# The shared expert's tiles moved into the attention loop, routed rows fetched by number, and the final sum as a stage of its own

### What does this kernel compute?

```python
# k = v = ctx, q = layernorm(x); per batch b, head h, channels i, j of the head, length l = 512
kv  = einsum('bhil,bhjl->bijhl', k, v)
y   = causal_convolution(kv, ssm_kernel[h])            # by FFT in the reference
out = einsum('bijhl,bhil->bjhl', y + kv * D[h], q)
x   = x + out
z   = layernorm(x)                                     # 4096 rows of 512
scores = softmax(z @ gate_w); topk_w, topk_idx = top_k(scores, 2)
g      = silu(einsum('td,edh->teh', z, w_gate)) * einsum('td,edh->teh', z, w_up)   # e: 8, h: 352
routed = einsum('teh,ehd,te->td', g, w_down, comb)     # comb holds topk_w at topk_idx
shared = silu(z @ sw_gate) * (z @ sw_up) @ sw_down     # width 2 * 352
out    = x + routed + shared
```

### What was edited?

Half a shared tile now rides in each step of the attention loop, twelve steps behind its head, so that 16 of the 32 shared tiles (32 halves) are made there; the last halves run after the last head, beside the router. The other 16 run in a second stage, where the routed weights are split. The hidden values of a shared tile are no longer scaled and kept in two float16 parts, but in two float32r parts, as are the shared down weights. Where the row sums of attention were made by 28 matmuls a head, VectorE adds twice and TensorE transposes four blocks. The two normalizations and the squares go from VectorE to ScalarE; several buffers that were double are single now. The second stage no longer copies rows into a sorted array: it scatters 8-byte pairs (row number, weight) into a slot table, and the routed stage gathers its rows by number with an indirect DMA. The sum of x, shared and routed results is a stage of its own without matmuls.

The order of work on each engine in the loop, before and after:

```diff
-            run_skewed(pe, H, [(2, convolve((0, 1))), (0, turn_c), (6, turn_normed), (7, route_logits), (2, convolve((2, 3))),
-                               (1, q_stage), (3, sum_terms)])
+            run_skewed(pe, H, [(2, convolve((0,))), tiles(pe, gate), tiles(pe, shared.up), (2, convolve((1,))), (6, turn_normed),
+                               (2, convolve((2,))), (0, turn_c), tiles(pe, shared.turn_h), (2, convolve((3,))), (1, turn_q),
+                               tiles(pe, shared.down), (3, turn_sums), (7, route_logits),
+                               at_step(H + 10, lambda: router.count(pe))], peeled=7)
...
-            run_skewed(act, H, [(0, backwards), (1, high), (0, extend_k), beside(act, split.high),
-                                (6, keep_turned), (1, extend_q)], peeled=5)
+            run_skewed(act, H, [tiles(act, shared.swish), (1, norm_q), (0, backwards), (6, high_turned), (1, high), (0, extend_k),
+                                tiles(act, shared.high), (1, extend_q), (0, squares), (5, norm_x2), at_step(3, gate_high),
+                                beside(act, split.high), at_step(H + 8, lambda: router.exponents(act))], peeled=7)
...
-            run_skewed(dve, H, [(8, keep_logits), (1, products), beside(dve, split.scale_of), (2, weigh((0, 1))),
-                                (4, add_x), (0, read_x), (4, read_x2), (1, norm_q), (5, norm_x2), (2, weigh((2, 3))),
-                                (7, low_turned), beside(dve, split.peaks_of), beside(dve, split.low_of)], peeled=5)
+            run_skewed(dve, H, [(1, products), (1, shift_of(0, q_rstd, q_done, q_shift)), (4, add_x), (8, keep_logits),
+                                at_step(H + 9, lambda: router.choose(dve)), at_step(H + 11, lambda: router.place(dve)),
+                                at_step(0, gate_peak), at_step(3, gate_scale), at_step(4, gate_low),
+                                (2, weigh((0,))), (0, read_x), tiles(dve, shared.hidden), (3, add_quarters), (2, weigh((1,))),
+                                beside(dve, split.scale_of), (3, add_last), (5, shift_of(1, n_rstd, xn_done, n_shift)),
+                                (4, read_x2), at_step(H + 8, route), tiles(dve, shared.low), (2, weigh((2,))), (6, low_turned),
+                                (2, weigh((3,))), tiles(dve, shared.result), beside(dve, split.peaks_of),
+                                beside(dve, split.low_of), at_step(H + 10, keep_pairs)], peeled=7)
...
-                                 (5, rstd_of(1, n_moments, n_eps, n_rstd)), (1, low), (2, add_halves((0, 1))),
-                                 (2, add_halves((2, 3)))], peeled=5)
+                                 (0, rstd_of(0, q_moments, q_eps, q_rstd)), (2, add_halves((0,))), (1, low),
+                                 (2, add_halves((1, 2, 3))), (4, rstd_of(1, n_moments, n_eps, n_rstd))], peeled=7)
```

The sums, and the shared tile's new steps (`tiles` gives a step the lag of 12):

```diff
-            def sum_terms(pair, u):
...
-                    for k in range(terms):
-                        mm = pe.matmul(ps_sum[:, lb * P:(lb + 1) * P], halves[:, u, lb, k, :], ident[:, :],
-                                       start=(k == 0), stop=(k == terms - 1))
+            def turn_sums(pair, u):
+                n = no(pair, u)
...
+                turn(ps_out, lambda lb: red[:, lb, :]).then_inc(summed, 1)
+            def add_quarters(pair, u):
+                n = no(pair, u)
+                dve.wait_ge(halves_done, LB * n + LB)
+                dve.tensor_tensor(quarters[:, :, :, :], halves[:, :, 0:2, :], halves[:, :, 2:4, :], ALU.add)\
+                   .then_inc(quarters_done, 1)
+    def gate(self, pe, pair, u):
+        if u == 0:
+            pe.wait_ge(self.x_loaded, 16 * pair + 16)
+
+        pe.wait_ge(self.hT_done, self.no(pair, u))
+        self.project(pe, pair, u, 0, self.ps_g[u % self.R], self.gate_done)
+
+    def up(self, pe, pair, u):
+
+        pe.wait_ge(self.y_done, self.no(pair, u) + 1)
+        self.project(pe, pair, u, 1, self.ps_u[u % self.R], self.up_done)
+    def down(self, pe, pair, u):
+        b, F, FB = u % self.R, self.s["F"], self.s["FB"]
+        _, _, down_hi, down_lo = self.parts
+        pe.wait_ge(self.hT_done, self.no(pair, u) + self.R)
+        for fb in range(FB):
+            n = min(P, F - fb * P)
+            for k, (h, w) in enumerate(((self.hT_hi, down_hi), (self.hT_hi, down_lo), (self.hT_lo, down_hi))):
+                mm = pe.matmul(self.ps_u[b][:, :], h[0:n, u % self.HR, fb, :], w[0:n, u, fb, :],
+                               start=(fb == 0 and k == 0), stop=(fb == FB - 1 and k == 2))
+        mm.then_inc(self.down_done, 1)
```

The routed rows, and the sum:

```diff
-                    sp.dma_start(x[:, w, :], rows[bass.ds((unroll * turn + w) * P, P), :]).then_inc(loaded[w], 16)
+                pool.tensor_copy(row_at[:, u, :], slot_row[:, bass.ds(2 * pair + u, 1)]).then_inc(row_done, 1)
+                pool.wait_ge(row_done, n)
+                pass_waits(pool, s)
+                pool.indirect_dma_start(out=x[:, u, :], out_offset=None, in_=xn_dram[:, :],
+                                        in_offset=bass.IndirectOffsetOnAxis(ap=row_at[:, u, :], axis=0)).then_inc(loaded[u], 16)
...
+def combine(nc, s, x2_dram, y_dram, slots, tops, out):
...
+        @block.gpsimd
+        def _(pool):
+            for t in range(TILES):
+                if t >= SL:
+                    pool.wait_ge(out_done, t - SL + 1)
+                for k in range(2):
+                    pool.indirect_dma_start(out=g[:, t % SL, k, :], out_offset=None, in_=y_dram[:, :],
+                                            in_offset=bass.IndirectOffsetOnAxis(ap=slots[:, k, t:t + 1], axis=0))\
+                        .then_inc(g_loaded[t % SL], 16)
```

More of the change, by code:

```diff
@@ L2 @@
+import math
 from contextlib import ExitStack
@@ L119, in views @@
         gu_hi, gu_lo, down_hi, down_lo = self.parts
+        raw = self.raw[slot]
         if kind < 2:
             at = slice(kind * F, (kind + 1) * F)
[L122 to L128, removed]
@@ L157, in peaks_of @@
[L157 to L167, removed]
@@ L169, in scale_of @@
[L169 to L179, removed]
@@ new lines, in views, with pieces, scaled, loads_until @@
+        return [(raw[:, 0:FB - 1, :],) + tuple(a[:, e, 0:FB - 1, :] for a in (down_hi, down_lo)),
+                (raw[0:last, FB - 1, :],) + tuple(a[0:last, e, FB - 1, :] for a in (down_hi, down_lo))]
+    def pieces(self, what, step):
+        return [(e, kind, 3 * e + kind, (2 if self.plain_down else 3) * e + kind) for e, kind in self.piece_at(what, step)]
+    def scaled(self, kind):
+        return not (self.plain_down and kind == 2)
+    def loads_until(self, n):
+        return 16 * sum(2 if m % 3 == 2 else 1 for m in range(n + 1) if m % self.slots == n % self.slots)
@@ new lines, in high @@
+    def high(self, act, step):
+        for e, kind, n, m in self.pieces("high", step):
+            i = n % self.slots
+            if self.scaled(kind):
+                act.wait_ge(self.scale_done, m + 1)
+            else:
+                act.wait_ge(self.loaded[i], self.loads_until(n))
+            for raw, hi, _ in self.views(kind, e, i):
+                if self.scaled(kind):
+                    last = act.activation(hi, raw, ACT.Copy, scale=self.scale[0:raw.shape[0], i, :])
+                else:
+                    last = act.activation(hi, raw, ACT.Copy)
+            last.then_inc(self.hi_done, 1)
@@ L186, in low_of @@
+    def low_of(self, dve, step):
+        for e, kind, n, m in self.pieces("low", step):
+            i = n % self.slots
+            dve.wait_ge(self.hi_done, n + 1)
+            for raw, hi, lo in self.views(kind, e, i):
+                if self.scaled(kind):
+                    last = dve.scalar_tensor_tensor(lo, raw, self.scale[0:raw.shape[0], i, :], hi, ALU.mult, ALU.subtract)
+                else:
+                    last = dve.tensor_tensor(lo, raw, hi.bitcast(F32), ALU.subtract)
             last.then_inc(self.lo_done, 1)
@@ L249, in __init__ @@
         self.goes_on = sb("goes_on", [P, E, TILES])
-        self.totals = sb("totals", [P, E, TILES])
-        self.sums = sb("sums", [P, E, TILES])
+        self.totals = room(E, TILES)
+        self.sums = room(E, TILES)
         self.starts = sb("starts", [P, TILES])
[L253 to L259, removed]
+        self.full = room(E, TILES)
+        self.tiles_of = room(E)
+        self.ends = room(E)
+        self.base = room(E)
+        self.row = room(TILES, E)
+        self.picked = room(TILES, E)
+        self.slot_f = room(2, TILES)
         self.tile_no = sb("tile_no", [P, NT])
-        self.passed = sb("passed", [P, NT, E - 1])
-        self.passed_n = sb("passed_n", [P, NT])
+        self.passed = room(NT, E - 1)
+        self.passed_n = room(NT)
         self.drawn = sem("drawn")
@@ L367, in attention, with fused @@
+def fused(nc, s, x, ctx_in, gate_w, kpad, x2_dram, xn_dram, xT_dram, table, slots, tops, pairs, tile_expert, ident,
+          shared_sources, shared_parts, shared_scales):
```

(155 more changed lines are left out.)

915 lines of the change are left out of this document (503 added, 412 removed).

### Where does the old version spend its time?

The page is one execution under the profiler, slowest core; times in us unless marked ns, Lnnn a source line. Parts: engine busy times, 40 slices in busy tenths (PEclk is TensorE's granted clock), DMA queues, the critical chain, the costliest instruction groups (busy, mean ns, idle before and its releaser), DMA issues. The chain is left out here.

```text
span 1600.7 us, 31862 instructions
## 1 busy us (share of the span) xinstructions
PE 1349.1 (84%) x9052; PEld 1004.4 (63%) x9053; DVE 1063.9 (66%) x2140; ACT 561.9 (35%) x989; POOL 666.3 (42%) x566
## 2 busy tenths in 40 slices
PE   1666788898888894379999998799999999997897
PEld 1666788898888894245555554466666666664454
DVE  2887899899999894566776666344444444443687
ACT  2122233333333321133343343244444444443222
POOL 3766699889999992123333332000000000000563
PEclk9787899899998997589999999899999999999899
DMA  4233456556565552445555655222222222222997
GB/s 142 84 116 85 120 151 168 140 159 169 139 165 155 156 138 91 141 151 193 192 192 194 192 195 173 67 84 87 79 85 85 79 87 84 79 88 74 304 319 246
DMA packets 110212, 225.78 MB, mean 141 GB/s; under 512 B 13664, under 2 KB 13664, under 8 KB 110176
## 3 DMA queue, kind: packets, MB, share of 16 engines
q1 hardware_dynamic: 94016, 170.16, 35.6%
q0 software_dynamic: 16160, 55.19, 10.2%
HBM read 130.76 MB, written 94.54 MB: 141 GB/s over the span
## 5 line engine op out<-in xcount | busy, mean ns | idle before, releaser
L598 PE MATMUL a_ps_y<-a_kv_hi,a_toep_hi 128*128 128x288 f32 x640 | 217.4, 340 | 102.1 <-DVE a_prods L794 52.9
L994 POOL DMA_INDIRECT l_g<-y_sorted,slots x64 | 64.3, 1005 | 526.8 <-POOLq L823 485.8
L1015 PE MATMUL e_ps_gu<-gu_hi,e_xT 128*128 x1152 | 282.3, 314 | 0.0
L598 PE MATMUL a_ps_y<-a_kv_lo,a_toep_hi 128*128 128x288 f32 x640 | 209.5, 327 | 0.0
L598 PEld LDWEIGHTS a_ps_y<-a_kv_hi,a_toep_hi 128*128 128x128 f32 x640 | 140.8, 220 | 109.5 <-issue 97.3
L598 PE MATMUL a_ps_y<-a_kv_hi,a_toep_lo 128*128 128x288 f32 x640 | 209.0, 326 | 0.0
L1015 PE MATMUL s_ps_gu<-shared_gu_hi,s_xT 128*128 128x352 f16 x768 | 190.5, 317 | 11.0 <-DMA s_xT<-xT_rows 11.0
L532 POOL TENSOR_TENSOR a_halves<-a_prods 128x512 f32<-128x512 f32 x128 | 185.7, 1464 | 11.3 <-DVE a_prods L794 9.9
L1015 PE MATMUL e_ps_gu<-gu_lo,e_xT 128*128 x576 | 180.6, 314 | 0.0
L518 POOL TENSOR_TENSOR a_kv_lo<-a_kv,a_kv_hi 128x2304 fp32r<-128x2304 f32 x32 | 164.3, 5135 | 22.0 <-ACT a_kv_hi L660 20.5
L1122 DVE SCALAR_TENSOR_TENSOR e_hid<-e_ps_gu,scales,e_gated 128x352 f32<-128x352 f32 x72 | 42.1, 584 | 172.2 <-PE e_ps_gu L1015 172.2
(11 more groups left out here) (182 smaller groups left out, 2744.6 us busy)
## 6 DMA issues: line engine op xcount, KB each, us to landing
x_sorted<-a_zero SPq DMA_DIRECT2D x72, 256.0 KB, 5.8
e_x<-x_sorted SPq DMA_DIRECT2D x72, 256.0 KB, 2.7
y_sorted<-e_y SPq DMA_DIRECT2D x72, 256.0 KB, 2.0
a_c_in<-in_ctx SPq DMA_DIRECT2D x32, 256.0 KB, 6.7
a_x_in<-in_x SPq DMA_DIRECT2D x32, 256.0 KB, 6.5
a_toep_hi<-kpad SPq DMA_DIRECT2D x32, 256.0 KB, 5.4
a_toep_lo<-kpad SPq DMA_DIRECT2D x32, 256.0 KB, 7.0
a_x_again<-in_x SPq DMA_DIRECT2D x32, 256.0 KB, 3.5
```

The lines of the kernel that those rows point to most:

```text
L598: mm = pe.matmul(out, w[:, u, t], m[:, u, r, :].rearrange("p b n -> p (b n)"), start=(ib == 0 and k == 0), stop=(ib == lb and k == 2))
L994: pool.indirect_dma_start(out=g[:, m % SL, k, :], out_offset=None, in_=y_dram[:, :], in_offset=bass.IndirectOffsetOnAxis(ap=slots[:, k, t: ...
L1015: mm = pe.matmul(out, xT[:, x_slot(w), a, kb, :], b[:, bass.ds(e, 1), kb, k * F:(k + 1) * F].rearrange("p a f -> p (a f)"), start=(kb == 0 ...
```

### How long did it take before?

| what | value |
| --- | --- |
| median of 3 runs | 1597.25 us (1596.41 to 1599.14) |
| span of the profiled execution | 1600.7 us |
| TensorE busy | 1349.1 us (84%) |
| VectorE busy | 1063.9 us (66%) |
| GpSimd busy | 666.3 us (42%) |
| ScalarE busy | 561.9 us (35%) |
| bytes moved | 225.78 MB, mean 141 GB/s |

### What was predicted before the run?

No engine was taken as full in the loop over heads. Terms +40, -20, +87, -107, -22 and -10, routed stage unchanged, made about -32: 1565 us, 8 in 10 between 1510 and 1620; faster by over 0.2% 0.70, slower 0.24.

### Did it help?

New time over old: 1.0491, so slower.

The changed kernel takes 1677.02 us (median of 4 runs, 1667.79 to 1679.01) against 1596.83 us for the kernel before (4 runs as well): a ratio, estimated over the runs, of 1.0491, with a 95% interval of 1.0463 to 1.0518. The forecast was 1565 us, so it had the wrong sign.

The account below looks back on a forecast made before the run.

Parts of the forecast that it names:

- A fused head: Loop over heads: a head carrying half a shared tile needs about 17.5 us of TensorE, 18.5 to 20 us with waits.
- some 2: Loop over heads: each of about 20 heads carrying tiles takes some 2 us more.
- +40 us: Loop over heads: total cost of about 20 heads carrying tiles at some 2 us more each.
- The heads ahead of the tiles: Loop over heads: heads before those carrying tiles are relieved, -20 us.
- The last ten half tiles: After the last head: ten half tiles alone in a chain through three engines, 8.7 us each, +87 us.
- the router's 22: After the last head: the router's 22 us hide under the last ten half tiles, -22 us.
- +65: Last head to second stage: +87 us for ten half tiles, -22 for the hidden router.
- The second stage shrinks: Stage beside the weight splitting: 48 halves become 32, at 6.7 us a half, -107 us.
- The last stage, -10: Closing stage: the sum alone moves 33.5 MB in about 112 us, against 121 us at 288 GB/s before; -10 us.
- The strongest way to the other side: Loop over heads: single buffers tie four engines to one order; head 23 us, kernel 1635 us; slower overall given 0.24.

### Why was the prediction wrong?

**The main cause of the slowdown is the shift: a VectorE operation of one number a partition (minus the mean times the reciprocal root of a normalization), held behind GpSimd.** With the shifts made by GpSimd and nothing else changed, the kernel took 1624.78 us instead of 1677.02, so 52.2 of the 80.2 us. When the normalizations of a head were given to ScalarE, VectorE kept two shifts; undisturbed one takes 0.15 us, and in the loop it took 1.61 us in the mean and up to 5.07 us, each held one ending within 0.03 us of a GpSimd operation, the longest with GpSimd's subtraction of the products' low part. The Trainium skill, "SBUF — State Buffer", section "Who interferes with whom", states that "A DVE instruction with two SBUF inputs contends with a GpSimd instruction that reads SBUF"; the same page, section "SBUF: two separate sides", states that the one which starts first gets the shared pair of ports for the whole instruction and the other fully blocks. The trace agrees: the shift reads moments and reciprocal roots from SBUF, started 0.50 us after the subtraction and took 5.07 us for 128 numbers, while products of the convolution's results (which come from PSUM) kept 0.68 us. The port itself was not isolated by a run.

The move was thus hardly a relief. In the kernel before, the normalizations on VectorE were held too: the first of a head in the mean 2.07 us, the second 1.46 us, together 3.5 us a head, against 3.2 us for the two shifts that stayed behind. In its timeline the first one ends 0.28 to 0.30 us after GpSimd's subtraction in all 14 heads from 360 to 640 us, and the second took 0.55 us in the one head where GpSimd was idle beside it, else 1.5. (A normalization reads one tensor and two columns of scalars, so the sentence quoted does not cover it; that it was held is what the trace shows.)

```profile
L745 DVE TENSOR_SCALAR a_qn<-a_x_in,a_moments,a_rstd 128x512 f32<-128x512 f32 x18 | 37.2, 2068 | 0.0
...
L754 DVE TENSOR_SCALAR a_xn<-a_x,a_moments,a_rstd 128x512 f32<-128x512 f32 x20 | 29.1, 1455 | 4.2 <-POOL a_rstd L509 4.2
```

```profile
436.45 5.18 POOL L518 TENSOR_TENSOR a_kv_lo<-a_kv,a_kv_hi 128x2304 fp32r<-128x2304 f32 x1 [0.79 <-ACT a_kv_hi L660]
439.11 2.80 DVE L745 TENSOR_SCALAR a_qn<-a_x_in,a_moments,a_rstd 128x512 f32<-128x512 f32 x1
```

**The second cause is the second stage, where VectorE made the low half of a hidden tile behind the next half tile's hidden values.** In the changed kernel the split into two parts comes after the transposition, so it stands between the transposition and the down product, and TensorE waited 53.8 us for it. Putting the low half first gave 22.3 us back. With both edits the kernel took 1603.39 us: undoing the two gives back 73.6 of the 80.2 us.

Point by point:

- *"A fused head should come to about 17.5 us of TensorE, and with the remaining waits I estimate 18.5 to 20 us; VectorE ... stays near 15."* TensorE's work was right, 244.9 us in 14 heads. The failing step is VectorE: the two normalizations were taken off in full, and the two shifts that stayed were not priced at all. VectorE's 248.8 us in 14 heads are 17.8 us a head, 3.2 of them in the shifts. A head took 20.2 us, only just above the estimate, but the old one took 16.6, so it is 3.6 us more and not some 2; with the shifts on GpSimd it took 18.0. From the tenth addition of x to the last, where +40 us were forecast, the changed kernel lost 57.7 us, and 13.4 with the shifts on GpSimd.
- *The heads ahead of the tiles gain 20 us by TensorE's relief.* Wrong in sign. From the first addition of x to the tenth the changed kernel needs 203.3 us, the old one 181.2. TensorE did lose the 3.4 us of term sums, but it was not what the old loop waited for: VectorE was busy 244 of 280 us there, GpSimd 231, TensorE 229, and without tiles and with the shifts on GpSimd TensorE had 12.6 us of work a head and the head still took the old 16.6 us. The shifts explain 9 us of the 22 lost (194.3 us with them on GpSimd); the cause of the other 13 stays open.
- *The last ten half tiles cost 87 us and hide the router's 22.* The sum was met, +61.6 us against +65, but in part by luck. The price of an undisturbed half was right, 8.7 us. The router was not hidden in full: the last five halves, among its operations, took 59.8 us, 16.5 more than at that price. What made up for it is that only nine whole halves are left after the last head, and that they run beside the tail of the last heads as well, which the kernel before had spent 17 us on ahead of its router.
- *The second stage shrinks by 16 halves of 6.7 us, -107.* It shrank by 44.4. The price of a half tile was taken as a constant, and it rose from 7.0 to 9.1 us (290.6 / 32), which is 67 us in all. The low half's place has 19.4 us of it (271.2 us with the low half first), the single buffer for the rows 12.9 (267.7 us with both edits, 254.8 with the rows loaded once as well). For the rest two things are read from the traces and not isolated: a half's own work on TensorE rose from 6.0 to 6.5 us, its down product's matmuls from 379 to between 402 and 458 ns; and the splitting of 24 pieces of weights stayed and now falls on 32 halves instead of 48, with VectorE idle ahead of the weights' peaks for 38.3 us when the rows were loaded once.
- *The last stage, -10.* It was -28.1: alone, its gathers and stores moved 325 GB/s instead of the 288 taken for it, and it took 96.7 us. (At 288 GB/s the 33.5 MB of the forecast would be 116 us, not 112.)
- *The strongest way to the other side was single buffers and one order of four engines, with a head of 23 us, 1635 us.* The side was right, and what bit is one engine's fixed order, VectorE's, and not the buffers: with the same buffers of products and rows, without tiles and with the shift on GpSimd, a head took 16.6 us as before. The single hidden tile was not tried by itself; with it, and the shift on GpSimd, a head took 18.0 us.

### What carries over to other kernels?

Price a move from one engine to another by what stays behind: a helper operation of one number a partition cost almost as much here as the whole operation that left (3.2 us a head against 3.5), as it read two SBUF operands beside a long GpSimd operation; look for small operations whose end coincides with the end of a GpSimd one. When a stage gives work away, find out which part of its time was fixed before dividing by the count of tiles. On an engine with a fixed order, put what another engine waits for ahead of what itself waits.

### What did the runs show of the hardware that was not expected?

- A half tile is 6.0 us of TensorE in the second stage of the kernel before, and in the loop it added only 1.0 to 1.4 us to a head. With the shift on GpSimd TensorE was busy 12.6 us of a head of 16.6 without tiles (167.49 of 220 us), so 4.0 us were free; with tiles it was busy 16.6 us, so only 4.0 us more, as the convolutions ran faster. The mean granted clock, between the levels of 1.2 and 2.4 GHz, was 0.88 of the upper one in the loop without tiles and 0.99 with them, and a convolution's matmul took 327 to 343 ns without and 297 to 318 with them. With the shift on VectorE it was 0.84 and 0.93, 334 to 357 ns and 299 to 322.
- A maximum over all partitions on GpSimd shows a span of 0.37 us, but in the loop GpSimd starts nothing for 6.1 to 7.7 us before and 6.7 to 7.0 us after it. One of them, in the changed kernel:

```profile
96.73 0.37 POOL L164 PARTITION_ALL_REDUCE a_w_peak<-a_w_peaks  x1 [6.13 <-issue]
103.80 0.25 POOL L730 TENSOR_SCALAR a_var_eps<-a_moments 128x1 f32<-128x1 f32 x1 [6.70 <-issue]
```

That is not a fixed price of the maximum: in the second stage of the kernel before, a copy starts 0.23 us after one starts.

```profile
701.86 0.36 POOL L147 PARTITION_ALL_REDUCE s_w_peak<-s_w_peaks  x1 [6.16 <-DVE s_w_peaks L166]
702.09 0.25 POOL L975 COPY s_rows_at<-slots 128x2 uint32<-128x2 uint32 x1
```

In the changed kernel the three heads with such a maximum took 25.8 to 27.8 us, the others ahead of the first half tile 18.3 to 20.6. The kernel before has two of them in its first heads, the changed one three, so they may have a part in the 13 us that its first heads lose beside the shift; no run took them out, and the heads of the kernel before that hold one (24.0 and 21.4 us) differ little from their neighbours (22.0 to 23.9).
